# Two scatters under way, counted by landings, and attention rows loaded in four column pieces

### What is the reference?

```python
h = tok_ref(x, W, b)                       # 128 x 92 tokens, 128 columns
h = h + attn_ref(layernorm(h), ...)        # a_x.reshape(-1, H*D) @ Wlt
t = layernorm(h)                           # 11776 tokens
gates = softmax(t @ Wr + br)
top_vals, top_idx = top_k(gates, 2); top_vals /= top_vals.sum()
for e in range(8):
    y = relu(t @ W1[e] + b1[e]) @ W2[e] + b2[e]
    out = out + combine[:, e:e+1] * y
h = h + out
```

### Which lines change?

Landings of scatters are counted in two semaphores that alternate from scatter to scatter, and each scatter waits until the one before it on its semaphore has landed. The waits for turned blocks and for hid_l ahead of scatters go. Whoever waits for landed scatters waits on both semaphores. A chunk's attention rows come by four DMAs of 256 columns each, with a semaphore for each; a piece is issued once its two column blocks of the chunk two before have been turned and the same piece of the chunk before has landed.

```diff
-NEXT_LOW = {2: 1}
+PIECES = 4
+UNDERWAY = 2
...
     if isinstance(n, int):
-        return 16 * sum(rows_of_tile(m) for m in range(n % 2, n + 1, 2))
-    return None
-SHORT = 16 * HALVES * (TR - HT // P)
+        return 16 * sum(rows_of_tile(m) for m in range(n + 1)) // UNDERWAY
+    return 16 // UNDERWAY * (TR * (n + 1) - HALVES * (TR - HT // P))
+def rows_sent(c):
+    return 16 * 2 * RT // UNDERWAY * (c + 1)
...
-                at_least(sp, aT_done, AC * (c - 1))
...
-                sp.dma_start(arow[q][:], rows.rearrange("(p r) n -> p r n", p=P)).then_inc(a_in[q], 16)
+                for k in range(PIECES):
+                    span = slice(k * H * D // PIECES, (k + 1) * H * D // PIECES)
+                    at_least(sp, aT_done, AC * (c - 2) + AC // PIECES * (k + 1))
+                    at_least(sp, a_in[k], 16 * c)
+                    sp.dma_start(arow[q][:, :, span], rows.rearrange("(p r) n -> p r n", p=P)[:, :, span]).then_inc(a_in[k], 16)
...
-            def scatter(c, q, first, last, *after):
-                pool_waits(*(after if first else ((trow_kept, 2 * c + 2), (posi_kept, c + 1))))
-                for choice, r in [(k // RT, k % RT) for k in range(first, last)]:
+            def scatter(c, q, first, last):
+                for k in range(first, last):
+                    turn, choice, r = k % UNDERWAY, k // RT, k % RT
+                    if k == 0:
+                        pool_waits((trow_kept, 2 * c + 2), (posi_kept, c + 1))
+                    pool_waits((scattered[turn], rows_sent(c - 1) + 16 * (k // UNDERWAY)))
                     pool.indirect_dma_start(
                         out=sorted_dram, out_offset=bass.IndirectOffsetOnAxis(ap=posi[:, q, choice, r:r + 1], axis=0),
-                        in_=trow[:, q, choice, r], in_offset=None).then_inc(scattered[q], 16)
+                        in_=trow[:, q, choice, r], in_offset=None).then_inc(scattered[turn], 16)
...
                 root2(c, q)
                 if after_first:
-                    scatter(c - 1, 1 - q, 3, 5, (rstd2_kept, c + 1))
-                    scatter(c - 1, 1 - q, 5, 2 * RT, turned(AC))
+                    scatter(c - 1, 1 - q, 3, 2 * RT)
...
-            for k in range(0, 2 * RT, 2):
-                scatter(NCH - 1, (NCH - 1) % 2, k, k + 2, (hidl_kept, FC + k // 2))
+            scatter(NCH - 1, (NCH - 1) % 2, 0, 2 * RT)
...
-                        if r in NEXT_LOW and is_tile(n + 1):
-                            pool_waits((hidl_kept, FC * (n + 1) + NEXT_LOW[r]))
+                        turn = r % UNDERWAY
+                        pool_waits((y_out[turn], results_sent(m - 1) + 16 * (r // UNDERWAY)))
                         pool.indirect_dma_start(
                             out=y_dram, out_offset=bass.IndirectOffsetOnAxis(ap=tin[:, b, r, D:D + 1].bitcast(I32), axis=0),
-                            in_=ytok[:, b % 2, r], in_offset=None).then_inc(y_out[b % 2], 16)
+                            in_=ytok[:, b % 2, r], in_offset=None).then_inc(y_out[turn], 16)
...
             def turn_a(c, j, q):
-                if j == 0:
-                    pe.wait_ge(a_in[q], ...)
+                if j % (AC // PIECES) == 0:
+                    pe.wait_ge(a_in[j // (AC // PIECES)], 16 * (c + 1))
```

More of the change, by code:

```diff
@@ L251, in build @@
         wherei = sb("wherei", [1, TILES], I32)
-        fillers = sb("fillers", [1, 2, 2])
-        real = sb("real", [1, 2, 2], I32)
+        fillers = sb("fillers", [1, 2])
+        real = sb("real", [1, 2], I32)
         second = ExitStack()
@@ L360, in build @@
         val_out = [sem("val_out0"), sem("val_out1")]
-        a_in = [sem("a_in0"), sem("a_in1")]
+        a_in = [sem(f"a_in{k}") for k in range(PIECES)]
         h_in = [sem("h_in0"), sem("h_in1")]
@@ L573, in load_tile @@
                                     min_val=0, max_val=SORTED_ROWS - w)
[L574 to L577, removed]
+                for turn in range(UNDERWAY):
+                    at_least(sp, y_out[turn], results_sent(n - XRING))
                 sp.dma_start(tin[:, q, 0:w // P], sorted_dram[bass.ds(row, w), :].rearrange("(p r) w -> p r w", p=P)
@@ L583, in _ @@
             sp.wait_ge(aT_done, AC * (NCH - 1))
-            for half in (0, 1):
-                sp.wait_ge(scattered[half], 16 * 2 * RT * ((NCH - 3) // 2))
+            for turn in range(UNDERWAY):
+                sp.wait_ge(scattered[turn], rows_sent(NCH - 4))
             load_tile(0, 0, 0)
@@ L593, in _ @@
                 load_w2(n, n)
-            full = [16 * 2 * RT * ((NCH + 1 - half) // 2) for half in (0, 1)]
             def tile(n, i, q):
@@ L610, in tile @@
                     sp.wait_ge(spares_in, 16 * SPARE)
-                    for half in (0, 1):
-                        sp.wait_ge(scattered[half], full[half])
+                    for turn in range(UNDERWAY):
+                        sp.wait_ge(scattered[turn], rows_sent(NCH - 1))
                     load_tile(STAR, 0, STAR)
@@ L622, in _ @@
             tiles(sp, tile)
[L623 to L627, removed]
+            sp.wait_ge(real_kept, 2)
+            most = results_sent(TILES - 1)
+            below_last, sent = (sp.value_load(real[0:1, k:k + 1], min_val=most - 16 // UNDERWAY * TR * (REST - PAIRED),
+                                              max_val=most) for k in (0, 1))
             def load_y(c, slot, first, landed):
@@ L631, in load_y @@
                              ).then_inc(landed, 16)
-            for half in (0, 1):
-                sp.wait_ge(y_out[half], below_last[half])
+            for turn in range(UNDERWAY):
+                sp.wait_ge(y_out[turn], below_last)
             for c in range(NCH):
@@ L641, in _ @@
                 load_y(c, low_in[c], T, low_landed[c // LOWS])
-            for half in (0, 1):
-                sp.wait_ge(y_out[half], sent[half])
+            for turn in range(UNDERWAY):
+                sp.wait_ge(y_out[turn], sent)
             for c in range(NCH):
@@ L650, in _ @@
                 load_y(c, high_in[c], 0, high_landed[c // HIGHS])
-            for half in (0, 1):
-                sp.wait_ge(y_out[half], most[half])
+            for turn in range(UNDERWAY):
+                sp.wait_ge(y_out[turn], most)
         @block.gpsimd
@@ L829, in root2 @@
                 nc.gpsimd.tensor_tensor(rstdB[:, q], varB[:], power[:], ALU.pow).then_inc(rstd2_kept, 1)
-            def scatter(c, q, first, last, *after):
-                pool_waits(*(after if first else ((trow_kept, 2 * c + 2), (posi_kept, c + 1))))
-                for choice, r in [(k // RT, k % RT) for k in range(first, last)]:
+            def scatter(c, q, first, last):
[4 more added lines that the diff above has]
+                    pool_waits((scattered[turn], rows_sent(c - 1) + 16 * (k // UNDERWAY)))
                     pool.indirect_dma_start(
                         out=sorted_dram, out_offset=bass.IndirectOffsetOnAxis(ap=posi[:, q, choice, r:r + 1], axis=0),
-                        in_=trow[:, q, choice, r], in_offset=None).then_inc(scattered[q], 16)
+                        in_=trow[:, q, choice, r], in_offset=None).then_inc(scattered[turn], 16)
             def chunk(c, i, q, more):
-                def turned(blocks):
-                    blocks += AC * (c + 1)
-                    return aTh_kept, min(blocks, AC * NCH) if isinstance(c, int) else blocks
                 after_first = not isinstance(c, int) or c > 0
@@ L1007, in keep_trow @@
                 at_least(act, shift_kept, c + 1)
-                at_least(act, scattered[q], 16 * 2 * RT * (c // 2) if isinstance(c, int) else 8 * 2 * RT * (c - q))
+                for turn in range(UNDERWAY):
+                    at_least(act, scattered[turn], rows_sent(c - 2))
                 act.wait_ge(goal_kept, SETUP)
@@ L1330, in weigh @@
                 at_least(dve, gapexp_kept, c + 1)
-                at_least(dve, scattered[q], 16 * 2 * RT * (c // 2) if isinstance(c, int) else 8 * 2 * RT * (c - q))
+                for turn in range(UNDERWAY):
+                    at_least(dve, scattered[turn], rows_sent(c - 2))
                 dve.wait_ge(goal_kept, SETUP)
@@ L1531, in count_fillers @@
                 for k, ends in ((0, NE - 2), (1, SEGS - 1)):
-                    for half in (0, 1):
-                        first = PAIRED + (STAR + PAIRED + half) % 2
-                        then(V.tensor_reduce(fillers[:, k, half:half + 1], past[:, first:REST:2, ends], AX_X, ALU.add))
+                    then(V.tensor_reduce(fillers[:, k:k + 1], past[:, PAIRED:REST, ends], AX_X, ALU.add))
                 for k in (0, 1):
[L1536 to L1539, removed]
+                    V.tensor_scalar(real[:, k:k + 1], fillers[:, k:k + 1], -16.0 / UNDERWAY * TR,
+                                    float(results_sent(TILES - 1)), ALU.mult, ALU.add).then_inc(real_kept, 1)
             def weigh_y(m, b):
                 at_least(dve, yt_done, m + 1)
[L1543 to L1546, removed]
+                for turn in range(UNDERWAY):
```

(1 more changed line is left out.)

### Where does the old version spend its time?

One profiled execution on the slowest core, in us unless ns is written; L12 is line 12 of the kernel. 1 busy time (PEld: TensorE's weight loads), 2 busy tenths in 40 slices (PEclk: granted clock), 3 DMA queues, 4 the chain that ended last, 5 costly groups with the idle time before them and its releaser, 6 DMA issues.

```text
span 1496.8 us, 31591 instructions
## 1 busy us (share of the span) xinstructions
PE 1396.8 (93%) x7812; PEld 1118.4 (75%) x7812; DVE 1184.9 (79%) x3231; ACT 1006.6 (67%) x2311; POOL 786.3 (53%) x888
## 2 busy tenths in 40 slices
PE   5899999999999999999998988889887999999993
PEld 4677888888888888888886766667666888888871
DVE  2989898989889898989897788777777766666655
ACT  1688787888788887878786677666654555555540
POOL 1675444444445444444442477766666565556661
PEclk9999999999999999999999999999998999999996
DMA  3422222222222222222223877666665787777779
GB/s 85 154 76 89 81 91 78 88 85 81 90 77 91 76 95 85 98 76 90 80 78 144 292 269 270 219 222 224 222 203 203 276 292 258 243 250 251 243 283 360
DMA packets 135458, 245.74 MB, mean 164 GB/s; under 512 B 31536, under 2 KB 95552, under 8 KB 132448
## 3 DMA queue, kind: packets, MB, share of 16 engines
q1 hardware_dynamic: 114608, 206.57, 39.5%
q0 software_dynamic: 13920, 31.33, 6.6%
q10 hardware_dynamic: 6864, 7.09, 1.4%
HBM read 99.85 MB, written 89.51 MB: 127 GB/s over the span
## 4 chain that ended last, share of the span: by engine, by line
PE 70%; DVE 10%; POOL 7%; issue 6%; DMA 2%; ACT 2%; SPq 1%; DVEq 0%; POOLq 0%; ACTq 0%
PE bank L402 15%; PE bank L404 13%; PE bank L403 13%; PE pair_ps L1686 10%; PE bank L1617 5%; PE bank L1711 5%; POOL sorted_scratch L835 4%; PE pair_ps L1853 1%; PE bank L1607 1%; POOL rstdB L829 1%; PE bank L1788 1%; DMA yearly<-y_scratch 1%; PE pair_ps L404 1%; PE pair_ps L402 1%; PE bank L1625 1%
## 5 line engine op out<-in xcount | busy, mean ns | idle before, releaser
L693 POOL TENSOR_TENSOR prob<-expo,inv 92x368 f32<-92x368 f32 x256 | 204.6, 799 | 392.2 <-DVE inv L1215 392.2
L870 POOL DMA_INDIRECT y_scratch<-ytok,tin x198 | 193.4, 977 | 124.9 <-issue 112.3
L835 POOL DMA_INDIRECT sorted_scratch<-trow,posi x184 | 179.6, 976 | 96.7 <-issue 58.5
L1686 PE MATMUL pair_ps<-z,xnT 128*92 128x368 f32 x512 | 200.1, 472 | 0.0
L1208 DVE TENSOR_REDUCE peak<-pair_ps 92x4 f32<-92x368 f32 x256 | 136.1, 532 | 71.4 <-PE pair_ps L1686 71.2
L1399 DVE SCALAR_TENSOR_TENSOR hid_l<-bank,hid_h 128x512 fp32r<-128x512 f32 (+1 forms) x159 | 103.5, 655 | 93.9 <-ACT hid_h L1036 93.0
L910 ACT ACTIVATE z<-bank 128x368 f32<-128x368 f32 x254 | 121.1, 477 | 62.9 <-PE bank L404 55.7
L949 ACT ACTIVATE w2s<-bank 128x368 fp32r<-128x368 f32 x256 | 122.5, 478 | 47.4 <-PE bank L404 43.6
L956 ACT ACTIVATE expo<-cent 92x368 f32<-92x368 f32 x256 | 130.3, 509 | 31.7 <-DVE cent L1220 28.7
L1036 ACT ACTIVATE hid_h<-bank 128x512 fp32r<-128x512 f32 (+1 forms) x159 | 90.6, 570 | 79.6 <-PE bank L404 78.1
L1235 DVE TENSOR_TENSOR w2s<-bank,w2s 128x368 fp32r<-128x368 f32 x256 | 136.2, 532 | 5.4 <-ACT w2s L949 2.5
(11 more groups left out here) (274 smaller groups left out, 3873.2 us busy)
## 6 DMA issues: line engine op xcount, KB each, us to landing
ax_scratch<-val SPq DMA_DIRECT2D x64, 736.0 KB, 3.5
arow<-ax_scratch SPq DMA_DIRECT2D x23, 2048.0 KB
w1t<-w1s SPq DMA_DIRECT2D x53, 512.0 KB, 3.1
w2t<-w2s SPq DMA_DIRECT2D x53, 512.0 KB, 3.0
tin<-sorted_scratch SPq DMA_DIRECT2D x46, 260.0 KB
xin<-in_x_dram SPq DMA_DIRECT2D x32, 372.0 KB
ywide<-y_scratch SPq DMA_DIRECT2D x32, 256.0 KB, 7.2
h_scratch<-hP SPq DMA_DIRECT2D x32, 184.0 KB, 5.2
```

The costliest lines, as they stand in the source:

```text
L693: nc.gpsimd.tensor_tensor(prob[:, k % 2], expo[:, k % 2], inv[:, k % 2].unsqueeze(2).to_broadcast([S, HH, S]), ALU.mult).then_inc(prob_kep ...
L835: pool.indirect_dma_start(out=sorted_dram, out_offset=bass.IndirectOffsetOnAxis(ap=posi[:, q, choice, r:r + 1], axis=0), in_=trow[:, q, ch ...
L870: pool.indirect_dma_start(out=y_dram, out_offset=bass.IndirectOffsetOnAxis(ap=tin[:, b, r, D:D + 1].bitcast(I32), axis=0), in_=ytok[:, b % ...
L1686: mm(score_ps[k % 2][0:S, 0:GT], xnT[:, q, b * S:(b + 1) * S], z[:, b, half * HH:(half + 1) * HH, :], start=True, stop=True).then_inc(scor ...
```

### What were the times without the change?

| | before |
|---|---|
| median of 3 runs | 1500.29 us (1500.17 to 1502.75) |
| the profiled execution's own time | 1498.81 us |
| its span in the profile | 1496.8 us |
| PE (TensorE) busy | 1396.8 us, 93% |
| DVE (VectorE) busy | 1184.9 us, 79% |
| ACT (ScalarE) busy | 1006.6 us, 67% |
| POOL (GpSimd) busy | 786.3 us, 53% |
| scatters of tokens, x184 | 179.6 us busy on POOL, 976 ns each |
| scatters of results, x198 | 193.4 us busy on POOL, 977 ns each |

### Did it help?

Slower: a run takes 10.2% more time than it did.

| | before | after |
|---|---|---|
| median | 1500.8 us (10 runs, 1499.52 to 1502.75) | 1654.37 us (9 runs, 1644.88 to 1663.85) |
| ratio, 95% interval | | 1.1023 [1.0998, 1.1049] |
| the profiled execution's own time, its span | 1498.81, 1496.8 us | 1656.72, 1654.9 us |

What follows compares the result with a forecast made beforehand. POOL was taken to pace the chunks and TensorE the tiles. Chunks adding 15 us, tiles 6 us and gates giving back at most 5 us were put at +15 us in total: 1514 us, range 1489 to 1570 us.

Steps and rivals of the forecast that it cites:

- POOL sets the pace of the chunks: Attention-row projection: POOL takes 12.6 us from root to root with eight scatters between, so a later scatter is a later chunk.
- two scatters at the price of one landing of 3.3 us: Chunks: eight scatters take 13.2 us, a chunk goes from 12.6 to about 13.3 us, adding 15 us over 22 chunks.
- a bound of 4.0 us from one tile: Last scatter of a tile started at 1180.58, the load waiting for it issued at 1184.59: landing at most 4.0 us.
- The tiles: Expert tiles: four scatters take 6.6 us against 6.41, holding TensorE 0.2 us in some 30 tiles, 6 us in all.
- The gates that go: Dropping the waits for hid_l and turned blocks lets the last chunk's scatters start earlier, at most 5 us back.
- The four pieces: Loading arow in four pieces carries the same bytes, and TensorE showed no wait for that load: no effect.
- The opposite case: Scatters land within 2.5 us, only old gates go and row loads spread out: about 1493 us; chance of faster 0.28.
- a case of 4 us landings: Chunks and tiles are both paced by landings of 4 us, and the time passes 1560 us; no separate chance given.

### Why was the prediction right in its direction and wrong in its size?

The main cause is the wait of every scatter for the landing of the scatter two before it. With the landing waits but one row load per chunk the kernel took 1669.05 us; with the row loads in four pieces but no landing waits 1499.57 us; with four instead of two scatters under way in the chunks 1551.59 us; and with the tiles' wait taken out as well 1503.28 us, within 0.2% of before.

- **That the change acts where POOL sets the pace of the chunks: right.** The prediction said that eight scatters stand between two roots in 12.6 us and that the router waits for the root. The period over all 22 chunks went from 12.84 to 17.77 us, and the routing's wait for the root from 19.2 to 101.7 us.

- **The step that failed: two scatters at the price of one landing of 3.3 us, and nothing more.** The prediction took 3.3 us as typical, under a bound of 4.0 us from one tile, and so had 13.2 us for the eight scatters of a chunk. As an average that came out, by luck, since no row had shown it: the 184 landings of the chunks, each read from the last count that its scatter adds to its semaphore in the trace, have a mean of 3.38 us. What failed is that such a landing, and nothing more, sets the pace. A step took the landing that POOL came to wait for, which was mostly one of the longer ones, and on top of it the time until POOL goes on, the wake-up. Between the first and the last root 62 landings stand in the chain of waits. They have a mean of 3.90 us and make up 241.8 of the 390.9 us, and with a wake-up of 0.8 us behind each some 291. A chunk was to take 13.3 us and took 17.77; the 15 us that the prediction added over the chunks were 108.

- **One part of that step: the wake-up, a term left out.** From a landing to the start of the scatter that waits for it pass another 0.80 us (the median of 88 waits in the chunks, those in which POOL stood idle when the landing came). No run takes it away by itself, so its share is an estimate. It comes from a replay, in which a scatter starts no earlier than the wake-up after the landing two before it, with the landings and POOL's other waits as in the trace. It gives 406 us from the first to the last of the 184 scatters, as measured (406.1); 354 us without the wake-up; and 394 us with it but with every landing at the mean of 3.38 us. So by this estimate the wake-up weighs about 50 us there, and the unevenness of the landings about 12.

- **The other part: landings stretched by the row loads.** Every chunk has 2 MB of rows to load. The 70 scatters of the chunks that had no row load beside them landed after 2.6 us in the mean, the 89 that had one for most of their time after 4.2 us, up to 6.4. With seven eighths of the row loads left out, the 22 periods took 322.4 us in place of 390.9, against 282.6 before: 69 us of the chunks' loss hang on these loads. The load had been under way all along, but nobody had waited in this stretch for the scatter just issued, so its price didn't show in any row.

- **The tiles: mechanism right, size low.** The prediction had four scatters at 6.6 us against a tile of 6.41, and 6 us in all. From the 19th to the last of the 53 weighings the median tile did take 6.62 us, but by another sum: two landings of 2.3 and 2.8 us and two wake-ups of 0.78, not two landings of 3.3. POOL has no slack left there, so every longer landing delays the tile: the mean over the same stretch went from 6.34 to 7.14 us (215.6 and 242.9 us for 34). With the first 18, half tiles among them, the loss is 44 us, and it went when the tiles' scatters were put back behind their old gates without the landing wait.

- **The gates that go: "at most 5 us back". Nothing came back.** The last chunk's last scatter started 22.4 us after the last root before, and 24.6 us after it with the change.

- **The four pieces: nothing, as predicted, while nobody waits for scatters** (0.9994 [0.9984, 1.0003]). Whether they give some time back beside the landing waits isn't shown (1.1023 with four pieces, 1.1096 with one load, with runs that overlap).

- **The opposite case, landings within 2.5 us and no wait added.** Many landings away from a row load were that short, but the wake-up alone would have made a step 3.3 us and four of them 13.2, over the 12.84 of before. With few rows loaded, where landings have a mean of 2.65 us, a period was 14.65 us.

- **The range.** The prediction also named a case of 4 us landings, with a time above 1560 us. By its own sum that case has 16 us for a chunk's scatters and 8 us for a tile's, which makes some 1620 us (an estimate: 22 chunks at 3.5 us more and 30 tiles at 1.6 us more, less the 5 us of the gates). That case came nearest to the time measured. The bound allowed 4.0 us, so a range that ends at 1570 left out a case that its rows hadn't ruled out. Its terms of 15, 6 and less 5 us also add up to 16, not 15, which changes nothing.

A page of the Trainium skill bears on the size of a bare landing: "DMA: Bandwidth & Descriptors", section "Anatomy of one DMA — SWDGE (gpsimd) path", fits 2.0 us plus bytes over 436 GB/s, mostly completion and not setup. For 128 rows of 520 bytes that would be an estimate of 2.15 us. The trace agrees to some tenths where no row load runs (half of the 70 landings without one beside them took between 2.29 and 2.47 us), and not beside one (mean 4.2 us, up to 6.4).

The same page of the Trainium skill, section "Queues, rings and completion order", says that each DMA engine takes turns between the queues that have work. The longer landings beside row loads, and their mean of 2.65 us without the bulk of them, agree with that; how the packets were interleaved no run here shows.

Open: the first root comes 5 us later than before in the profiled execution (844.9 against 840.1 us), and from 838.4 to 843.6 us in the other runs; what moves it wasn't tried.

### What carries over to other kernels?

Waiting for landings turns a queue that only has to be fast enough into a round trip: the pace becomes scatters under way divided by landing plus wake-up. An average landing is no price for it, since in program order the longer landings hold up the shorter ones. Before such a wait is put in, take the landing at its worst stretch, beside the largest load that runs at the same time (here 6.4 us and not 2.4), add the wake-up (0.8 us), and divide by the spacing that the issuing engine has today (1.27 us). As an estimate, (2.4 + 0.8) / 1.27 makes three under way and (6.4 + 0.8) / 1.27 makes six; measured here, four cost only 0.3 us per chunk. A wait that stands in the program order of an engine also delays what stands behind it, here the root on which the routing hung.

### What did the runs show of the hardware?

- A scatter of 128 rows of 520 bytes to DRAM landed 2.6 us after its start on POOL in the mean of the 70 scatters without a row load beside them (half of them between 2.29 and 2.47 us, the longest 5.2), and after 4.2 us in the mean of the 89 that had a load in four pieces beside them for most of their time (2.3 to 6.4 us). Beside one load of 2 MB it was 6.0 us in the mean of 45. Issuing took 0.97 to 1.05 us in both cases.
- POOL started the next scatter 0.80 us (in the chunks) and 0.78 us (in the tiles) after the landing that it waited for, in the median of 88 and 78 waits. Where the landing had come long before, a wait cost nothing that shows: 0.30 us stand between two scatters with or without it.
- TensorE's granted clock was 0.78 to 0.91 of 2.4 GHz in the windows between 840 and 1260 us, where before it was 1.00 in most and 0.86 to 0.97 in the rest: an average over times at 2.4 and at 1.2 GHz. TensorE had come to wait 22 times there, for up to 8.4 us. Its busy time rose from 1396.8 to 1447.3 us with the same 7812 matmuls. How much of the 154 us that adds wasn't tried by itself; it is gone in the run that took 1503.28 us, whose mean clock was 0.977 against 0.938.
